# A two-layer decoder: feature transposes in their own bank, one table of attention steps per engine, node biases split later

## The edit

Three parts. First, the head: the transposes of the query features go to bank 6, half a batch at a time, ScalarE copies them out with the 1e-4 added (VectorE did), and TensorE forms the next batch's query products as soon as VectorE has taken the last ones out of banks 0 and 1. The squared norms and the query and key products are signalled apart, and the context's copies on ScalarE stand behind the second batch's key features. Second, the feed-forward: each engine has a table that says ahead of which leaf each step stands; the leaves' order is the same. The norm of batches 2 and 3 moves from ahead of leaf 0 to ahead of leaf 4. Third, GpSimd splits the node biases after the cross-attention's work instead of ahead of it, and clears the first stack before the second split.

```diff
         def _(pool) ...
-                    pool.wait_ge(dd_ps, n)
+                    pool.wait_ge(hn_ps, n)
...
-                    if g == RING1:
+                    if g == 2 * RING1:
                         powers(1, 2 * SUB, T)
...
             pool.wait_ge(kmax_all, 1)
+            power(B)
+            power(B + 1)
+            split(B)
+            pool.wait_ge(bias_ready, 2)
+            clear(0)
+            split(B + 1)
+            power(B + 2)
+            run(*RUNS[0])
             pool.wait_ge(in_tab, 32)
             p = bias_p[:, 9 * P:NB]
             for j in range(3):
...
-            power(B)
-            power(B + 1)
-            split(B)
-            split(B + 1)
-            power(B + 2)
-            pool.wait_ge(bias_ready, 2)
-            clear(0)
-            run(*RUNS[0])
             ffn()
```

```diff
-        SPOTS = {"score": 0, "weigh": 1, "mix": 2, "turn_f": 4}
-        SPOTS_V = {"weigh": 2, "attend": 4, "route_f": 6}
-        LAST_SPOTS = {"score": 0, "weigh": 1, "mix": 1, "turn_f": 2}
-        LAST_SPOTS_V = {"weigh": 1, "attend": 2, "route_f": 3}
...
+        TENSOR_AT = {("turn", 1): 0, ("turn", 2): 4, ("score", 0): 7, ("mix", 0): 10, ("turn_f", 0): 11,
+                     ("turn", 3): 12, ("score", 1): 14, ("mix", 1): 16, ("turn_f", 1): 18, ("score", 2): 20,
+                     ("mix", 2): 22, ("turn_f", 2): 23, ("score", 3): 25, ("mix", 3): 26, ("turn_f", 3): 27,
+                     ("next", NEXT[0]): 28, ("next", NEXT[1]): 32}
+        SCALAR_AT = {("turn", 1): 0, ("turn", 2): 4, ("weigh", 0): 10, ("mix", 0): 10, ("turn_f", 0): 11,
+                     ("turn", 3): 12, ("weigh", 1): 16, ("mix", 1): 16, ("turn_f", 1): 18, ("weigh", 2): 22,
+                     ("mix", 2): 22, ("turn_f", 2): 23, ("weigh", 3): 26, ("mix", 3): 26, ("turn_f", 3): 27,
+                     ("next", NEXT[0]): 29, ("next", NEXT[1]): 32}
+        VECTOR_AT = {("route", 1): 1, ("norm", 1): 4, ("route", 2): 10, ("weigh", 0): 10, ("attend", 0): 11,
+                     ("route", 3): 16, ("weigh", 1): 17, ("route_f", 0): 17, ("attend", 1): 20, ("route_f", 1): 23,
+                     ("weigh", 2): 24, ("attend", 2): 25, ("route_f", 2): 25, ("weigh", 3): 27, ("attend", 3): 28,
+                     ("route_f", 3): 29, ("next", NEXT[0]): 29, ("next", NEXT[1]): 32}
...
             def ffn():
-                dve.wait_ge(x_ready, 2 * B)
-                ffn_norm(1, 2 * SUB, T)
-                for what, i in STAGES_V:
+                for what, i in steps(VECTOR_AT):
...
+                    elif what == "norm":
+                        dve.wait_ge(x_ready, 2 * B)
+                        ffn_norm(1, 2 * SUB, T)
```

```diff
         def _(act) ...
-                    act.wait_ge(qft_ps, n)
+                    act.wait_ge(qft_ps, SUB * n)
                 nc.scalar.activation(eq, zq, ACT.Exp).then_inc(eq_ready, 1)
+                for s in range(SUB):
+                    act.wait_ge(qft_ps, SUB * n + s + 1)
+                    nc.scalar.activation(qf_t[:, SUB * n + s, :, :], bank(6).rearrange("p (g n) -> p g n", g=HG),
+                                         ACT.Copy, bias=1e-4).then_inc(qft_ready, 1)
...
         def _(dve) ...
-                dve.wait_ge(dd_ps, n + 1)
+                dve.wait_ge(ddq_ps, n + 1)
...
-                dve.wait_ge(qft_ps, n + 1)
-                nc.vector.tensor_scalar(qf_t[:, SUB * n:SUB * n + SUB, :, :],
-                                        psum[:, 0:2 * BANK].rearrange("p (s g n) -> p s g n", s=SUB, g=HG),
-                                        1e-4, None, ALU.add).then_inc(qft_ready, 1)
...
         def _(pe) ...
+            features(0, 0)
+            half_norms(0)
+            features(0, 1)
+            for n in range(B):
                 if n + 1 < B:
                     pre(n + 1)
-                pe.wait_ge(eq_ready, n + 1)
-                for s in range(SUB):
-                    for g in range(HG):
-                        j = (s * HG + g) * P
-                        i = nc.tensor.transpose(psum[:, j:j + P], eq[:, j:j + P], identf[:, :])
-                i.then_inc(qft_ps, 1)
+                    features(n + 1, 0)
+                turn_q(n, 0)
+                if n + 1 < B:
+                    half_norms(n + 1)
+                    features(n + 1, 1)
+                turn_q(n, 1)
```

More of the change, by code:

```diff
@@ L201, in decoder_program @@
         y_ps, x_ready = sem("y_ps"), sem("x_ready")
+        ddq_ps, hn_ps = sem("ddq_ps"), sem("hn_ps")
         sq_ready, dd_ps, zq_ready, zk_ready = sem("sq_ready"), sem("dd_ps"), sem("zq_ready"), sem("zk_ready")
@@ L321, in finish_sp @@
             sp.wait_ge(out_done, 16 * T)
-        ORDER, STAGES, STAGES_V = [], [], []
         NEXT = (2 * B, 2 * B + 1)
-        SPOTS = {"score": 0, "weigh": 1, "mix": 2, "turn_f": 4}
-        SPOTS_V = {"weigh": 2, "attend": 4, "route_f": 6}
-        LAST_SPOTS = {"score": 0, "weigh": 1, "mix": 1, "turn_f": 2}
-        LAST_SPOTS_V = {"weigh": 1, "attend": 2, "route_f": 3}
[L334 to L352, removed]
@@ new lines, in decoder_program @@
+        ORDER = [(b, s, f) for b in range(B) for s in range(SUB) for f in range(3)]
+        ORDER += [(b, s, 3) for b in range(B) for s in range(SUB)]
+        TENSOR_AT = {("turn", 1): 0, ("turn", 2): 4, ("score", 0): 7, ("mix", 0): 10, ("turn_f", 0): 11,
+                     ("turn", 3): 12, ("score", 1): 14, ("mix", 1): 16, ("turn_f", 1): 18, ("score", 2): 20,
+                     ("mix", 2): 22, ("turn_f", 2): 23, ("score", 3): 25, ("mix", 3): 26, ("turn_f", 3): 27,
+                     ("next", NEXT[0]): 28, ("next", NEXT[1]): 32}
@@ L354, in last_tree, with steps @@
+        def steps(spots):
+            for g in range(len(ORDER) + 1):
+                for step, at in spots.items():
+                    if at == g:
+                        yield step
+                if g < len(ORDER):
+                    yield "leaf", g
         def last_tree(g):
@@ L712, in _ @@
                 if n >= 1:
-                    act.wait_ge(qft_ps, n)
+                    act.wait_ge(qft_ps, SUB * n)
                 nc.scalar.activation(eq, zq, ACT.Exp).then_inc(eq_ready, 1)
-            for half in range(2):
-                act.wait_ge(ctxt_ps, half + 1)
-                copy(ctx_t[:, half * BANK:(half + 1) * BANK], bank(2 + 4 * half), ctxt_ready)
+                for s in range(SUB):
+                    act.wait_ge(qft_ps, SUB * n + s + 1)
+                    nc.scalar.activation(qf_t[:, SUB * n + s, :, :], bank(6).rearrange("p (g n) -> p g n", g=HG),
+                                         ACT.Copy, bias=1e-4).then_inc(qft_ready, 1)
             act.wait_ge(nkmax_ready, 1)
             for n in range(B):
+                if n == 2:
+                    for half in range(2):
+                        act.wait_ge(ctxt_ps, half + 1)
+                        copy(ctx_t[:, half * BANK:(half + 1) * BANK], bank(2 + 4 * half), ctxt_ready)
                 if n >= 2:
@@ L790, in ffn @@
                 kept = 0
-                for what, i in STAGES:
+                for what, i in steps(SCALAR_AT):
                     if what == "turn":
@@ L811, in ffn @@
                                 a.then_inc(scaled, 1)
[L812 to L816, removed]
                     elif what == "weigh":
@@ L979, in _ @@
                 link(nc.vector.tensor_reduce(sv, ddq, AX.X, ALU.max))
+                dve.wait_ge(hn_ps, n + 1)
                 link(nc.vector.tensor_tensor(sv, half_norm[:, 0, :], sv, ALU.add))
@@ L982, in _ @@
                                         sv.unsqueeze(2).to_broadcast([P, 2 * H, M]), ALU.subtract).then_inc(zq_ready, 1)
+                dve.wait_ge(dd_ps, n + 1)
                 nc.vector.tensor_reduce(kmax[:, SUB * n:SUB * n + SUB],
@@ L1462, in _, with features, half_norms @@
             pre_v(0)
-            for n in range(B):
+            def features(n, w):
+                if n == 0 and w == 0:
+                    pe.wait_ge(feat_ready, 1)
                 if n >= 1:
[L1465 to L1468, removed]
+                    pe.wait_ge(zk_ready if w else zq_ready, n)
                 pe.wait_ge(qk_ready, n + 1)
                 fw = feat_w[:, :, :].rearrange("p h m -> p (h m)")
-                for w in range(2):
-                    for s in range(SUB):
-                        nc.tensor.matmul(bank(2 * w + s), qk_f[n % 2][:, w, s * P:s * P + P], fw, start=True, stop=True)
+                for s in range(SUB):
+                    i = nc.tensor.matmul(bank(2 * w + s), qk_f[n % 2][:, w, s * P:s * P + P], fw, start=True, stop=True)
+                i.then_inc(dd_ps if w else ddq_ps, 1)
+            def half_norms(n):
                 pe.wait_ge(sq_ready, n + 1)
+                if n >= 1:
+                    pe.wait_ge(zk_ready, n)
                 for w in range(2):
@@ L1478, in _, with turn_q @@
                         i = nc.tensor.matmul(bank(7, j, j + H), sq[:, w, s * P:s * P + P], half16[:, :], start=True, stop=True)
```

(26 more changed lines are left out.)

## What the kernel has to compute

```python
# block 1, batch by batch: q, k, v by head (16 heads of 8, 32 features)
dd = einsum('bhnd,md->bhnm', data * d ** -0.25, proj)
diag = 0.5 * sum(data_n * data_n)
stab = max(dd, axis=-1) if is_query else max(dd)      # keys: one maximum over all of them
f = exp(dd - diag - stab) + 1e-4

# block 3
xn = (x - mean) / sqrt(std + 1e-5)
q, k, v = fff_q(xn), fff_k(xn), fff_v(xn)             # 3 trees
att = softmax(q @ k.T / sqrt(128))
y = xn + att @ v
out = y + fff_f(y)                                     # a fourth tree
# fff: 8 routing decisions pick one of 256 leaves for each token;
#      h = act(x @ w1[leaf] + b1[leaf]);  h @ w2[leaf] + b2[leaf]
```

## Where the time went without the edit

| | |
|---|---|
| median of 3 runs | 824.07 us |
| the profiled execution: time, span | 824.71 us, 823.0 us |
| PE, DVE, ACT, POOL busy | 672.5, 602.7, 435.1, 321.7 us |
| head, from the first feature maximum to the last key difference | 26.67 to 75.16 us |
| node-bias split on POOL (L621 to L627) | 78.33 to 103.77 us |
| first leaf gather issued, last leaf gather issued | 229.19 us, 441.69 us |
| gathers by GpSimd (queue q0) | 69.47 MB |
| granted TensorE clock in 60 to 80, 80 to 140, 280 to 420 us | 0.73, 0.50, 1.00 |

### One profiled run, no edit

How to read it: one execution, slowest core, us unless ns; L and a number is a source line. 1 busy time by engine, 2 the same in 40 slices (tenths; PEclk the granted TensorE clock), 3 DMA queues, 4 the chain that set the end, 5 groups by cost and what they waited for, 6 DMA issues and landing times. The chain is left out here.

```text
span 823.0 us, 14572 instructions
## 1 busy us (share of the span) xinstructions
PE 672.5 (82%) x4864; PEld 507.7 (62%) x4864; DVE 602.7 (73%) x2447; ACT 435.1 (53%) x1046; POOL 321.7 (39%) x315
## 2 busy tenths in 40 slices
PE   3875985998757889888877879989987698888888
PEld 1434741555426777777657746665545487888888
DVE  5588448674459889898658577778734699999984
ACT  1122110556207978789877525556674665555562
POOL 3023742210143413233114622223001588888883
PEclk9896555999858999999998889999998989999999
DMA  7000011110078979799855112111100000000000
GB/s 239 3 1 3 1 44 38 43 41 3 1 307 320 346 298 351 285 345 400 314 212 212 43 50 74 42 43 46 39 2 1 0 2 5 4 4 5 5 4 7
DMA packets 38913, 86.07 MB, mean 105 GB/s; under 512 B 3984, under 2 KB 30128, under 8 KB 30646
## 3 DMA queue, kind: packets, MB, share of 16 engines
q0 software_dynamic: 9216, 69.47, 22.2%
q1 hardware_dynamic: 29622, 15.66, 6.7%
HBM read 74.42 MB, written 0.52 MB: 91 GB/s over the span
## 5 line engine op out<-in xcount | busy, mean ns | idle before, releaser
L809 ACT ACTIVATE arena<-arena,hact 128x128 f32<-128x128 f32 x512 | 155.1, 388 | 1.0
L703 ACT ACTIVATE arena<-psum 128x512 f32<-128x512 f32 (+1 forms) x192 | 101.0, 561 | 56.1 <-PE psum L1425 55.6
L604 POOL TENSOR_TENSOR arena<-arena 128x1024 f32<-128x1024 f32 x64 | 121.1, 1911 | 22.0 <-DVE arena L1267 16.4
L1129 DVE CUSTOM_DVE_ANT_0 arena<-arena,fx 128x128 f32<-128x128 f32 x384 | 106.0, 347 | 0.3
L860 ACT ACTIVATE psum<-arena,tneg 128x1024 f32<-128x1024 f32 x64 | 71.5, 1118 | 61.8 <-DVE arena L1267 29.2
L1760 PE MATMUL psum<-arena 128*128 128x128 f32 x688 | 90.0, 291 | 17.2 <-DVE arena L1267 10.4
L1760 PEld LDWEIGHTS psum<-arena 128*128 128x128 f32 x688 | 85.9, 205 | 19.7 <-DVE arena L1267 12.4
L940 DVE TENSOR_REDUCE rowmax<-psum 128x2 f32<-128x512 f32 x128 | 81.4, 687 | 21.9 <-PE psum L1407 20.0
L1640 PE MATMUL psum<-identf,arena 128*128 128x128 f32 x544 | 74.6, 291 | 20.9 <-ACT arena L809 20.1
L1640 PE MATMUL psum<-arena,identf 128*128 128x128 f32 x544 | 78.8, 299 | 15.4 <-ACT arena L809 14.6
L1640 PEld LDWEIGHTS psum<-arena,identf 128*128 128x128 f32 x544 | 70.5, 206 | 23.7 <-issue 16.2
(11 more groups left out here) (230 smaller groups left out, 1200.0 us busy)
## 6 DMA issues: line engine op xcount, KB each, us to landing
arena<-parts SPq DMA_DIRECT2D x144, 64.0 KB
w_sb<-attn_w SPq DMA_DIRECT2D x1, 768.0 KB, 7.9
x<-x_in SPq DMA_DIRECT2D x1, 512.0 KB, 4.3
fx<-ctx_in SPq DMA_DIRECT2D x1, 512.0 KB, 4.7
picked<-mask_in SPq DMA_DIRECT2D x1, 512.0 KB, 6.4
wq_sb<-peer_wq SPq DMA_DIRECT2D x1, 512.0 KB, 8.3
down_sb<-table_down SPq DMA_DIRECT2D x1, 512.0 KB, 9.3
up_sb<-table_up SPq DMA_DIRECT2D x1, 512.0 KB, 8.7
```

The lines of the kernel that those rows point to most:

```text
L604: nc.gpsimd.tensor_tensor(grid[k % 3].rearrange("p (i j) -> p i j", i=PK), sim[:, t, h, :].unsqueeze(2).to_broadcast([P, PK, PK]), sim[:, ...
L703: nc.scalar.activation(probs[k % (2 * HG)][:, 0:w], bank(2 + k % 2, 0, w), ACT.Exp, scale=float(D) ** -0.5).then_inc(probs_ready, 1)
L809: a = nc.scalar.activation(w, w, ACT.Copy, scale=hact[i % 2][:, l:l + 1])
L1129: i = nc.vector.tensor_tensor_reduce(w, w, src, 1.0, r[:, LW * E + l:LW * E + l + 1], ALU.mult, ALU.add, hid[g % 4][:, l:l + 1])
```

## Timing with the edit

Change in run time: -1.0%.

The changed kernel takes 814.50 us as the median of 4 runs (812.65 to 817.65), beside 823.57 us for the kernel before (821.83 to 824.61, 4 runs). The ratio is 0.9896, with a 95% interval of 0.986 to 0.9932: 9 us are won where 25 were forecast.

The account below looks back on a forecast made before the run. VectorE was taken to set the pace in the head and to release the gathers in the feed-forward. From 824 us, 8 for the head and 17 for the feed-forward came off, giving 799 us, range 785 to 813.

Parts of the forecast that it names:

- Head, 8 us forecast: In the head, removing VectorE's wait for transposes and its copy, about 2.2 us in each of four batches, saves 8 us.
- Feed-forward, 17 us forecast: In the feed-forward, moving steps removes part of VectorE's waits for scores, tree logits and norm powers, saving 17 us.
- some 30 us in waits: In the feed-forward, VectorE's waits from where its steps stand could together give some 30 us, though not all would go.
- Node biases, "nothing, or a microsecond": Moving GpSimd's node-bias split from a time when TensorE is what is waited for brings nothing, or a microsecond.
- The other side: In the feed-forward, late steps starve gathers by about 9 us at five places: 45 us lost, 844 us; slower: chance 0.07.

## Review

### Where the prediction held, and where it failed

The prediction was 824 - 8 (head) - 17 (feed-forward) - 0 (node biases) = 799 us, with a range of 785 to 813. Measured were 814.5 us. The main cause: of 20.8 us won inside the feed-forward, VectorE lost 13.6 us again in a pause right behind it, because the new table puts the norm of the second causal-attention batch behind the last leaf, and GpSimd's queue holds the first batch's work behind that norm's power. A second cost, 4.3 us by the medians, came from the moved node-bias split, which slowed VectorE on the path.

**Head, 8 us forecast: the size right, in part by luck.** The working was 2.2 us in each of four batches, for VectorE's 1.23 us copy and its wait for the transposes. The last key maximum comes at 68.29 instead of 77.27 us, 9.0 us earlier, but 3.35 us of that are there at the first feature maximum (23.32 instead of 26.67 us), which waits for the query products alone now; the sum had no term for it. From the first maximum to the last key maximum it is 45.0 us instead of 50.6: 5.6 us, where 8.8 were reckoned (43.5 and 43.7 us in two other kernels with the same head). The second batch won 2.5 us as forecast, the last 1.8. The first won 0.1, since VectorE now waits 2.08 us for the key products, and the third 1.2: it was never only the copy and the wait that filled it, as two small operations beside a GpSimd memset took 3.61 and 2.81 us (2.12 and 3.46 before). The gain doesn't melt by itself: with the node biases at their old place the first leaf gather came at 217.90 us instead of 229.19. No run undid the head's part alone.

**Feed-forward, 17 us forecast: right inside the leaf stream, wrong in where the forecast stopped.** The idea was that VectorE loses some 30 us in waits that come from where its steps stand, and that a good half of them goes. From the first gather to the last leaf's addition the time fell from 241.7 to 220.9 us, and the waits that VectorE's rows show in it from 44.5 to 27.3 us in all; its wait of 14.2 us for the scores is gone, and that for the powers fell from 8.1 to 2.3 us. The step that failed is the unspoken one, that a leaf stream ending earlier starts the next attention as much earlier. In the kernel before, VectorE went from the last leaf's addition (470.89 us) to the first row maximum (471.17 us) without a pause, since the second batch was prepared ahead of leaf 30. In the changed kernel it is prepared behind leaf 31: GpSimd waits 13.33 us for the variance, and only then splits the first batch's q and k at 439.14 us, 11.8 us after ScalarE had them ready. VectorE idles for 13.55 us.

That this is the cause and not a companion is shown twice. With only GpSimd's order changed (that power behind the first split), the pause fell from 13.55 to 2.25 us, and the kernel took 810.5 us (804.95 to 813.75). With the preparation ahead of leaf 30 again on the three other engines the pause was gone and the kernel took 809.4 us. Not all of the pause is to be had: from the activation of leaf 29 to the first row maximum the changed kernel takes 30.4 us, these two take 20.9 and 24.3 us, and the whole kernel gained 4.0 and 5.1 us.

A part of the 20.8 us was no gain at all but this preparation, moved out of the stretch. Put back ahead of leaf 30, it costs 6.6 us there (11.54 us between two activations of ScalarE instead of 4.94). So what the tables brought in this kernel is small: with them alone undone it took 816.6 us, 2.1 us more than the changed one by medians, with ratios to the kernel before of 0.9911 to 0.9961 and 0.986 to 0.9932 that overlap; the profiled executions differ by 6.5 us from the first gather to the first row maximum. That is the measure of the term that was put at 17. With the preparation ahead of leaf 30 the tables are worth 7.2 us (809.4 beside 816.6).

**Node biases, "nothing, or a microsecond": wrong, in sign too.** The step looked only at whether GpSimd is waited for, and not at what it does to its neighbour. The split now runs beside the maxima of the last cross-attention batch. Five VectorE operations on 32 columns took 6.70 us instead of 1.06, each slow one ending with a GpSimd instruction, and TensorE waited 5.27 us for their result. With the split back ahead of the cross-attention the kernel took 810.2 us instead of 814.5; with the split's ten operations replaced by a single memset at the new place, which leaves the biases out, 806.7 us, and in both the five operations took 0.17 to 0.19 us each. The move also has a good side: from the last key maximum to GpSimd's power for the last cross-attention batch it is 77.6 us (68.29 to 145.84), against 81.0 us with the biases at the old place (66.54 to 147.51).

The Trainium skill, in "SBUF — State Buffer", section "SBUF: two separate sides", says that VectorE and GpSimd share a port pair which is "an **exclusive lock**, not a bandwidth split", held for the whole instruction. This trace agrees: the slow operations end 0.04 to 0.06 us after the GpSimd instruction that ran beside them. VectorE's row maxima, which read PSUM, kept their time: beside the same split, groups of three and five took 1.89 and 3.37 us (155.37 and 158.42 us), as they did in the kernel before with no split beside them (560.41 and 563.50 us).

**The other side.** The forecast's strongest way to a slower kernel was that late routing starves the gathers at five places of 9 us each. In the changed kernel GpSimd waits for leaf numbers three times behind the first gather: 8.03 us (at 297.38), 4.09 us (332.18) and 17.12 us (419.72). The waits are real, but 45 us were not lost: VectorE waited 7.3 us in all for gathers to land, 6.2 of them ahead of the very first leaf, and ScalarE between 310 and 440 us never waited for hidden values, and waited for TensorE alone but for 0.6 us; it was busy for 114.27 of those 130 us, against 105.31 before. By this reading ScalarE had become the pace of the leaf stream; no run tested it.

**Together.** By the two traces: 9.0 us won in the head, 3.3 lost ahead of the feed-forward, 20.8 won in it, 13.6 lost behind it, 2.6 lost in the rest of the kernel (354.4 us from the first row maximum to the end, 351.8 before), which leaves 10.3 us of the span. Single executions scatter by up to 3 us at such milestones, so these are the parts of this pair of traces. With both costs taken back at once, the preparation ahead of leaf 30 and the biases at the old place, the kernel took 803.5 us. The range held that kernel, not this one; it was too narrow at the top because it allowed for no loss outside the stretches that the change was meant for. What the 2.6 us are was not looked into; with the tables undone the rest took 351.2 us, in the other five kernels with the new tables 352.6 to 356.6.

### What to carry to other kernels

When a change shortens a stage, look at the first instruction of the next stage and at every queue that feeds it; a stage that used to hide the next one's preparation may now end ahead of it. In an in-order queue, a step for a later batch that waits for a late result belongs behind the work of the earlier batch: changing this order on GpSimd alone took the pause from 13.55 to 2.25 us, and the kernel from 814.5 to 810.5. Work on an idle GpSimd isn't free while VectorE does small SBUF operations on the path: look at what VectorE does in that window before moving it there.

### What the runs showed of the hardware

How much VectorE's small operations stretch beside GpSimd was not expected: 0.17 to 0.19 us each became 1.06 to 2.13 us, beside GpSimd instructions on only three partitions. The one operation of 0.18 us among them started at 163.79 us, as one GpSimd instruction had ended (163.71 us) and the next began. A GpSimd instruction that only writes does it too: in the head two casts of VectorE on 3 partitions by 128 columns took 3.61 and 2.81 us beside memsets of 4096 columns, and 0.21 us ahead of them.

TensorE's granted clock differed between executions of kernels that are the same up to there, and milestones with it. With the biases at the old place, one kernel ran at half clock (1.2 GHz) from 203.7 to 207.0 us and again from 213.9 to 234.3 us, the other from 203.1 to 237.2 us without a break; in the stretch from 190 us to the first fall TensorE had been busy for 9.3 of 13.7 us in the one and 9.1 of 13.1 us in the other. The first gather came at 217.90 us in the first and at 221.06 us in the second, though GpSimd's power for the last cross-attention batch stood at 147.51 and 147.24 us. That the clock made the whole difference is not shown. A difference of 3 us between two single executions is therefore no evidence by itself here; it takes the medians, the waits inside a trace, or the same sign in several kernels.
